# Four batches of attention on one core: the last three steps of a batch run inside the first three of the next, and the V projections move to the seam

**Profile.** One profiled execution on the slowest core, in us unless ns is written; L12 is line 12 of the kernel. 1 busy time (PEld: TensorE's weight loads), 2 busy tenths in 40 slices (PEclk: granted clock), 3 DMA queues, 4 the chain that ended last, 5 costly groups with the idle time before them and its releaser, 6 DMA issues. The chain is left out here.

```text
span 2212.8 us, 31114 instructions
## 1 busy us (share of the span) xinstructions
PE 1963.3 (89%) x13120; PEld 1025.0 (46%) x13120; DVE 921.1 (42%) x1948; ACT 806.6 (36%) x1457; POOL 162.4 (7%) x157
## 2 busy tenths in 40 slices
PE   0499999999999969999959999999999998799997
PEld 0244444444444435655534444444444453465554
DVE  5446436435534524443432632542461452433432
ACT  2135426425534623222312542552453263322221
POOL 1300000000000002100040000010010000210100
PEclk9989999999999989999979999999999999899999
DMA  3200000000000033100000000000000000510000
GB/s 103 83 1 2 1 1 1 1 1 1 1 1 1 1 82 111 58 1 1 1 29 1 1 1 1 1 1 1 1 1 1 1 2 9 150 54 1 20 20 19
DMA packets 48794, 42.36 MB, mean 19 GB/s; under 512 B 16944, under 2 KB 37424, under 8 KB 48304
## 3 DMA queue, kind: packets, MB, share of 16 engines
q1 hardware_dynamic: 40720, 35.47, 5.4%
q10 hardware_dynamic: 7936, 4.91, 1.0%
HBM read 35.31 MB, written 5.06 MB: 18 GB/s over the span
## 5 line engine op out<-in xcount | busy, mean ns | idle before, releaser
L885 DVE TENSOR_REDUCE qp<-banks 128x1 f32<-128x512 f32 (+3 forms) x1024 | 441.4, 484 | 351.1 <-PE banks L613 350.6
L771 ACT ACTIVATE probs<-banks 128x512 f32<-128x512 f32 (+1 forms) x768 | 362.1, 523 | 288.8 <-PE banks L621 288.7
L613 PE MATMUL banks<-k_t,q 31*128 31x512 f32 (+3 forms) x2048 | 402.0, 489 | 6.2 <-ACT k_t L750 6.2
L621 PE MATMUL banks<-q,k_t 32*128 32x512 f32 (+3 forms) x2048 | 384.5, 470 | 0.0
L1180 PE MATMUL banks<-fx_hi,gu 128*128 128x512 f16 (+1 forms) x704 | 268.5, 381 | 2.9 <-ACT hid L1260 2.9
L1180 PE MATMUL banks<-fx_lo,gu 128*128 128x512 f16 (+1 forms) x704 | 266.8, 379 | 0.0
L613 PEld LDWEIGHTS banks<-k_t,q 31*128 31x128 f32 x2048 | 174.5, 191 | 97.1 <-issue 44.2
L589 PE MATMUL banks<-tri,ident_b 128*128 128x128 bf16 (+1 forms) x768 | 182.8, 251 | 22.1 <-DVE qp L885 21.6
L589 PEld LDWEIGHTS banks<-tri,ident_b 128*128 128x128 bf16 x768 | 71.9, 97 | 259.1 <-issue 123.3
L597 PE MATMUL banks<-tri_t,ident_b 128*128 128x128 bf16 (+1 forms) x768 | 178.5, 239 | 0.3 <-ACT probs L771 0.3
L621 PEld LDWEIGHTS banks<-q,k_t 32*128 32x128 f32 x2048 | 167.8, 184 | 16.3 <-issue 7.6
(11 more groups left out here) (158 smaller groups left out, 2173.0 us busy)
## 6 DMA issues: line engine op xcount, KB each, us to landing
w_room<-in_gate_q_t SPq DMA_DIRECT2D x20, 256.0 KB, 3.0
w_room<-in_up_q_t SPq DMA_DIRECT2D x20, 256.0 KB, 3.5
w_room<-in_down_q_t SPq DMA_DIRECT2D x20, 256.0 KB, 4.0
out<-x SPq DMA_DIRECT2D x4, 1024.0 KB, 4.3
x<-in_Wqkv_t SPq DMA_DIRECT2D x4, 768.0 KB, 7.2
x<-in_x SPq DMA_DIRECT2D x1, 3072.0 KB, 11.5
w_room<-gate_up_b_parts ACTq DMA_DIRECT2D x8, 352.0 KB, 9.0
x<-in_x SPq DMA_DIRECT2D x1, 1024.0 KB, 12.1
```

Of the source, the lines that this page charges most:

```text
L613: t = pe.matmul(dst[:, o:o + w], q1[r:r + ROWS_S, n % 2, i * P:(i + 1) * P], k_t[r:r + ROWS_S, n % 3, 0:w], start=False, stop=last, skip_g ...
L621: t = pe.matmul(dst[:, o:o + w], k_t[r:r + ROWS_T, n % 3, j * P:(j + 1) * P], q2[r:r + ROWS_T, n % 2, S - w:S], start=False, stop=last, sk ...
L771: act.activation(probs[:, (b * PAIRS + p) % 3, h, o:o + w], room(("T", b, head_unit(p, part, h)))[:, 0:w], ACT.Exp).then_inc(p_ready, 1)
L885: t = dve.tensor_reduce(qp[:, i, 2 * p + h, NEG_MAX:NEG_MAX + 1], src[:, o:o + w], AX.X, ALU.max, negate=True)
```

**Timings so far.**

- time, median of 3: 2212.52 us (2210.65 to 2213.21)
- profiled execution: 2214.58 us, span 2212.8 us
- mean granted TensorE clock: 0.96 of full speed
- TensorE matmul (PE) busy: 1963.3 us, 89%
- VectorE (DVE) busy: 921.1 us, 42%
- ScalarE (ACT) busy: 806.6 us, 36%
- GpSimd (POOL) busy: 162.4 us, 7%

**Task.**

```python
x = x + attn_a(layernorm(x))
x = x + ffn(layernorm(x))
x = x + attn_b(layernorm(x))      # the 4 x 512 rows
x = x + ffn(layernorm(x))

def attn_a(h):
    qkv = clip(einsum('bsd,ed->bse', h, Wqkv), -8, 8)
    q, k, v = split(qkv, 3)
    q, k = layer_norm(q, q_w, q_b), layer_norm(k, k_w, k_b)
    scores = einsum('bqhd,bkhd->bhqk', q, k) * hd**-0.5 + slopes * rel   # heads of 16
    probs = softmax(where(causal, scores, -1e30))
    return einsum('bhqk,bkhd->bqhd', probs, v) @ Wout.T
# attn_b: q, k, v = h @ Wq.T + bq, ...; no layer_norm, no clip, no slopes; out @ Wo.T + bo
```

**Change tried.** A batch now has 18 steps. Steps 0 to 15 hold S of their pair, steps 3 to 17 hold T of pair s - 3, and T of the last pair stands in step 0 of the next batch, beside its S. The quads that were finished in steps 18 to 20 are finished in steps 0 to 2 of the next batch; three steps stand by themselves after the last batch. The V projections of the next batch stand at the end of step 17, one pair before and one after the turns of its first queries and keys (for the first batch, likewise, ahead of step 0), and VectorE finishes them in step 3. ScalarE now copies them out of PSUM in attention B also, where VectorE read them directly. The output projection stands in steps 3 and 4.

```diff
-            LAST_STEP = PAIRS + 4
+            STEPS = PAIRS + 2
+            TAIL = 3
+            ALL_STEPS = [(b, s) for b in range(B) for s in range(STEPS)] + [(B, s) for s in range(TAIL)]
+            def scored(b, s):
+                return s if b < B and s < PAIRS else None
+            def turning(b, s):
+                if s >= TAIL:
+                    return b, s - TAIL
+                return (b - 1, PAIRS - 1) if b >= 1 and s == 0 else None
+            def starting(b, s):
+                if s % 2 == 1 and s >= 5:
+                    return b, s // 2 - 2
+                return (b - 1, QUADS - 1) if b >= 1 and s == 1 else None
+            def ending(b, s):
+                if s % 2 == 0 and s >= 6:
+                    return b, s // 2 - 3
+                return (b - 1, QUADS - 2 + s // 2) if b >= 1 and s in (0, 2) else None
...
 # TensorE, one step
-                        p = s if s < PAIRS else None
-                        turned = s - 3 if 3 <= s < PAIRS + 3 else None
+                        p, turned = scored(b, s), turning(b, s)
...
-                        if s in (0, 1):
-                            project(b, 4 + s)
-                        if s in (2, 3) and b >= 1:
-                            output(b - 1, s - 2)
-                        if s == LAST_STEP and b + 1 < B:
+                        if s in (3, 4) and b >= 1:
+                            output(b - 1, s - 3)
+                        if s == STEPS - 1 and b + 1 < B:
+                            project(b + 1, 4)
                             turn_q(b + 1, 0)
                             turn_k(b + 1, 0)
+                            project(b + 1, 5)
...
 # VectorE, finish_values
+                            src = tmp[:, u % 4, :].rearrange("p (h d) -> p h d", d=HD)
+                            dve.wait_ge(evac, b * 12 + u + 1)
                             if is_b:
-                                dve.wait_ge(proj, b * 12 + u + 1)
-                                dve.scalar_tensor_tensor(
-                                    out=dst, in0=room(("project", b, u)).rearrange("p (h d) -> p h d", d=HD),
-                                    scalar=c_qkv, in1=biases.rearrange("p (h d) -> p h d", d=HD), op0=ALU.mult,
-                                    op1=ALU.add).then_inc(v_ready, 1)
+                                dve.tensor_tensor(dst, src, biases.rearrange("p (h d) -> p h d", d=HD), ALU.add)\
+                                    .then_inc(v_ready, 1)
...
 # VectorE, one step
-                        if s in (0, 1):
-                            finish_values(b, 4 + s)
-                        if s in (2, 3) and b >= 1:
-                            add_out(b - 1, s - 2)
+                        if s == 3 and b < B:
+                            finish_values(b, 4)
+                            finish_values(b, 5)
+                        if s in (3, 4) and b >= 1:
+                            add_out(b - 1, s - 3)
```

More of the change, by code:

```diff
@@ L429, in attention, with next_quad, maxed_quad @@
             PROJECTIONS = [(i, 1) for i in range(NT)] + [(i, 0) for i in range(NT)] + [(i, 2) for i in range(NT)]
+            ALL_STEPS = [(b, s) for b in range(B) for s in range(STEPS)] + [(B, s) for s in range(TAIL)]
[5 more added lines that the diff above has]
+                return (b - 1, PAIRS - 1) if b >= 1 and s == 0 else None
+            def next_quad(b, s):
+                return s // 2 + 1 if b < B and s % 2 == 1 and s // 2 + 1 < QUADS else None
+            def maxed_quad(b, s):
+                return s // 2 - 1 if b < B and s % 2 == 0 and s >= 2 else None
+            def starting(b, s):
[6 more added lines that the diff above has]
+                return (b - 1, QUADS - 2 + s // 2) if b >= 1 and s in (0, 2) else None
             def head_unit(p, part, h):
@@ L434, in slot_uses @@
             def slot_uses():
[L435 to L445, removed]
-                        if s in (0, 1):
-                            uses += [("project", b, 8 + 2 * s + half) for half in range(2)]
-                        if s in (2, 3) and b >= 1:
-                            uses += [("out", b - 1, 2 * (s - 2) + half) for half in range(2)]
+                uses = [("project", 0, u) for u in range(12)]
+                for b, s in ALL_STEPS:
+                    p, turned = scored(b, s), turning(b, s)
+                    for part in range(3):
+                        if s >= PAIRS and b + 1 < B and part < 2:
+                            uses += [("project", b + 1, 4 * (s - PAIRS) + 2 * part + half) for half in range(2)]
+                        for h in range(2):
+                            if p is not None:
+                                uses.append(("S", b, head_unit(p, part, h)))
+                            if turned is not None:
+                                uses.append(("T", turned[0], head_unit(turned[1], part, h)))
+                    if s == STEPS - 1 and b + 1 < B:
+                        uses += [("project", b + 1, u) for u in range(8, 12)]
+                    if s in (3, 4) and b >= 1:
+                        uses += [("out", b - 1, 2 * (s - 3) + half) for half in range(2)]
                 return uses + [("out", B - 1, i) for i in range(NT)]
@@ L453, in turn_uses @@
                 uses = [("q1", 0, 0), ("k", 0, 0)]
[L454 to L465, removed]
-                        if s in (2, 3) and b >= 1:
-                            uses += [("attn", b - 1, 2 * (s - 2)), ("attn", b - 1, 2 * (s - 2) + 1)]
-                        if s == LAST_STEP and b + 1 < B:
-                            uses += [("q1", b + 1, 0), ("k", b + 1, 0)]
+                for b, s in ALL_STEPS:
+                    if next_quad(b, s) is not None:
+                        uses += [("q1", b, next_quad(b, s)), ("k", b, next_quad(b, s))]
+                    if maxed_quad(b, s) is not None:
+                        uses.append(("q2", b, maxed_quad(b, s)))
+                    if ending(b, s) is not None:
+                        uses.append(("o",) + ending(b, s))
+                    if 12 <= s < 16 and b + 1 < B:
+                        uses.append(("norm", b + 1, s - 12))
+                    if s in (3, 4) and b >= 1:
+                        uses += [("attn", b - 1, 2 * (s - 3)), ("attn", b - 1, 2 * (s - 3) + 1)]
+                    if s == STEPS - 1 and b + 1 < B:
+                        uses += [("q1", b + 1, 0), ("k", b + 1, 0)]
                 return uses + [("attn", B - 1, i) for i in range(NT)]
@@ L485, in quad @@
                 return b * QUADS + n
-            EVACS = 8 if is_b else 12
             Q_TILES = {0: ((3, 0, 512),), 1: ((2, 0, 384), (0, 384, 128)), 2: ((1, 0, 256),)}
@@ L522, in take @@
                                 pe.wait_ge(p_ready, b * 6 * PAIRS + i + 1)
-                            elif kind == "project" and is_b and i >= 8:
-                                pe.wait_ge(v_ready, b * NT + i - 8 + 1)
                             elif kind == "project":
-                                pe.wait_ge(evac, b * EVACS + i + 1)
+                                pe.wait_ge(evac, b * 12 + i + 1)
                             else:
@@ L572, in turn_q @@
                         if n == 0:
-                            pe.wait_ge(evac if is_b else qk_ready, b * 8 + 8)
+                            if is_b:
+                                pe.wait_ge(evac, b * 12 + 8)
+                            else:
+                                pe.wait_ge(qk_ready, b * 8 + 8)
                             pe.wait_ge(setup_done, 1)
@@ L591, in masks @@
                         if turned is not None:
-                            dst = take(("T", b, head_unit(turned, part, h)))
+                            dst = take(("T", turned[0], head_unit(turned[1], part, h)))
                             if part == 1:
@@ L603, in products @@
                             pe.wait_ge(k_ready, quad(b, p // 2) + 1)
-                        if part == 0 and turned is not None and turned % 2 == 0:
-                            pe.wait_ge(q2_ready, quad(b, turned // 2) + 1)
+                        if part == 0 and turned is not None and turned[1] % 2 == 0:
+                            pe.wait_ge(q2_ready, quad(turned[0], turned[1] // 2) + 1)
                         tiles = list(zip(Q_TILES[part], K_TILES[part]))
@@ L618, in products @@
                                 if turned is not None:
-                                    n, r = quad(b, turned // 2), (2 * (turned % 2) + h) * HW
-                                    dst = room(("T", b, head_unit(turned, part, h)))
+                                    n, r = quad(turned[0], turned[1] // 2), (2 * (turned[1] % 2) + h) * HW
+                                    dst = room(("T", turned[0], head_unit(turned[1], part, h)))
                                     t = pe.matmul(dst[:, o:o + w], k_t[r:r + ROWS_T, n % 3, j * P:(j + 1) * P],
@@ L672, in step @@
                     def step(b, s):
-                        n = s // 2
```

(115 more changed lines are left out.)

**Estimate beforehand.** TensorE was taken to bound both attentions, with the change touching only six seams. The sum 6 x (2.8 + 2.4 + 2) + 4, about 47 us saved, gave 2165 us, range 2148 to 2184.

**After the run.** Faster: a run takes 2.9% less time than it did.

The kernel after takes 2146.34 us (2145.79 to 2147.15) where the kernel before takes 2211.59 us: 65 us less, a ratio of 0.9705 (95% interval 0.9689 to 0.9722). The profiled execution has a span of 2145.4 us. The direction was right; the time lies just under the range, and the gain is 18 us larger than forecast.

The account below looks back on a forecast made before the run.

Parts of the forecast that it names:

- S and T side by side: At each of six seams, the last pair's T joins the next batch's first S: 2.8 us less per seam.
- Waits covered: In steps 19 and 20, TensorE's waits of 0.74, 0.80 and 0.85 us should be covered: 2.4 us per seam.
- The clock: After the seam's gaps TensorE runs at the lower clock; avoiding this was estimated at 2 us for a mean seam.
- The starts: At the two starts, V projections fill waits of the first batch: a guess of 4 us more gained.
- The way to a loss that was named: First queries' wait and step 3's VectorE load stall TensorE 9 us at every seam: about 2220 us; slower had chance 0.04.

**Why the prediction was right in direction and too small.**

The main cause is TensorE's clock, and the step of the prediction that failed is the term for it. In the kernel before the clock falls to half behind the gaps of each seam and of the first batch, with TensorE busy while it is down. With plain extra matmuls put into those gaps, and every wait and every step left as it was, the kernel went from 2211.6 to 2175.7 us: 36 of the 65 us. When the V projections were then at the seam in place of such fills, with the batches still apart, it took 2162.5 us (13 less); with the overlap as well, 2146.3 us (16 less). By the two traces, attention A went from 721.5 to 681.5 us and B from 717.6 to 687.2. That is 70 us; the rest of the execution took 3 us longer in the trace after.

The prediction added up four terms, 47 us in all:

- **S and T side by side, 2.8 us a seam.** The T of the last pair, joined to the next batch's first S, was to cost nothing more. Right: the two start 0.01 us apart, and putting the batches apart again made a seam's stretch in attention A 2.4 us longer, 2.3 of it TensorE's busy time. Over all seams the overlap as a whole is worth 16 us, where this term alone was forecast at 17.
- **Waits covered, 2.4 us a seam.** Three waits of TensorE at the seam (0.74, 0.80 and 0.85 us) were to vanish. They do, but the net is smaller: TensorE's idle time in a seam's stretch of attention A fell by 1.6 us (11.8 to 10.2). All of that comes from the V projections: without the overlap the idle time is 10.3 us. The 1.54 us that the overlap covers in the last quad come back as 1.42 us of waits for VectorE, which the prediction did not have. It also left out two waits of the seam, 0.81 us, which vanishes, and 0.87, which stays as 1.01.
- **The clock, 2 us a mean seam.** This term failed. The first products at 1.91 instead of 1.13 us were read rightly as the lower clock, but how long it lasted was guessed instead of read. The trace before has 10.2 us at a granted clock of 0.50 behind the first seam, all of it busy. With only the seams' gaps filled, the seams' stretches of attention A shortened by 4.7, 5.6 and 3.0 us, those of B by 4.6, 5.7 and 7.6. That is 31 us over six seams by the trace, and 21 us by the medians (2211.6 to 2190.8 us), where 12 was forecast. The Trainium skill, page "TensorE: Matmul & The Clock Gate", section "Terms", prices time at the lower clock at one minus the clock's share; an estimate by it is 5.1 us for 10.2 us at half, and the 4.7 us measured at that seam agree.
- **The starts, 4 us in all.** V projections in the waits of the two first batches were a guess of 4 us. Far too little for attention A: its first batch gained 12.7 us, that of attention B 3.2. The 4.90 us wait for the normalised q is filled by a V projection, and the clock, 0.94 in that stretch of A, stays at 1.00; with plain matmuls in the same gaps that stretch was 8.9 us shorter, so most of the 12.7 is the clock here too. Filling the gaps of both first batches saved 15 us beyond the seams.

At the first seam of attention A the parts nearly add up: 4.7 us of clock, 2.3 of busy time for T and 1.6 of idle time are 8.6 of the 8.8 us gained.

The way to a loss that was named, the first queries waiting for the normalised q and k and VectorE held up by four V copies in step 3, did not come about. The first queries do wait, but only without the V projection ahead of them: 1.72 us at the first seam with the overlap alone (VectorE writes that q until 267.05 us, the turn starts at 267.15), nothing in the kernel after. The four V copies did not stall TensorE enough to show: the stretches of attention A with a seam have 10.2 us idle.

The effects are not additive. The V projections at the seam alone gain 49 us and the overlap alone 40, together 65. Either one by itself brings back much of the clock: the second stretch of attention A, at 0.97 before, runs at 1.00 with the V projections alone and at 0.98 with the overlap alone, and what is back cannot be gained again. Not separated is what each gap by itself does to the clock, and why the fills at the seams gained 31 us in the traced execution and 21 in the median.

**What to carry to other kernels.**

Where an engine has a clock that falls behind gaps, a gap costs more than its length: look at the granted clock of the stretch behind it, measure how long it is down, and, where it is down to half and the engine is busy, add half of that (here 4.7 us for 10.2). A cheap test that separates the clock from the wait is to put matmuls whose results are overwritten into the gap: if the kernel gets faster with more work and no wait shortened, the clock was the price. Time several executions of it, for here they spread by 12 us. Then look for real work that is free to move there, as the V projections were; order such moves by the gap they fill, and expect two of them that work on the same gaps not to add up.

**What was not expected of the hardware.**

Behind five gaps of 0.74 to 0.87 us each, 4.07 us in all within 8.5 us, the clock was at half for 10.2 us, though TensorE was busy between and behind them; with those gaps filled it stayed at 1.00. With V projections standing between the gaps, three of 0.74, 0.80 and 1.01 us left it at 1.00. The Trainium skill, page "TensorE: Matmul & The Clock Gate", section "A second HAM failure mode: psum-queue depth-cycling", tells of short idle times between groups of matmuls that make the clock fall and rise; this trace agrees, with gaps under 0.9 us.

The granted clock does not tell all: in the kernel after, the first nine projection matmuls of attention A take 0.61 to 0.63 us each instead of 0.38, though the column reads 1.00 there. So a stretch is better read with the duration of a known matmul beside its clock.
